# Moving the split of the last expert and the routing work of unit 6 around the last route

### Which function is being tuned?

```python
x = _layernorm(x + attn(x)); x = _layernorm(x + xattn(x, ctx_512))
logits = xt @ router_w + router_b                      # xt: 4096 x 512, router_w: 512 x 8
probs = softmax(logits); gate = max(probs); idx = argmax(probs)
out_all = einsum('th,ehd->ted', xt, expert_w) + expert_b
y = gate[:, None] * take_along_axis(out_all, idx[:, None, None], axis=1)[:, 0]
x = _layernorm(x + y)
```

### What was edited?

On TensorE `sum_before` of unit 6 moves ahead of the last `route`. On ScalarE the exponentials of unit 6 move ahead of the copy that follows the last `route`; those of unit 5 stay in their step but no longer stand behind a split. The two halves of expert 7's split move out of the step of unit 6: the high half behind the exponentials of unit 7, the low half behind the table on VectorE. The amount of work is unchanged.

```diff
                 turn(u)
+                if u == UNITS - 1:
+                    sum_before(UNITS - 2)
                 if u + 1 < UNITS:
                     project(u + 1, 3)
                 route(u)
...
             steps(step)
-            sum_before(UNITS - 2)
             turn_logits(UNITS - 1)
             sum_before(UNITS - 1)
...
+                if u == UNITS - 1:
+                    exponentials(u - 1)
                 act.wait_ge(lt_psum, u + 1)
                 if u:
                     act.wait_ge(l_psum, u)
                 act.activation(logits_t[:, :], ps[0:E, LT_BANK, :], ACT.Copy).then_inc(lt_ready, 1)
-                if u + 1 < UNITS:
+                if u + 1 < E - 1:
                     expert_high(u + 1)
-                if u:
+                if 0 < u < UNITS - 1:
                     exponentials(u - 1)
                 if u + 1 < UNITS:
                     x2_normalise(u + 1)
...
             exponentials(UNITS - 1)
+            expert_high(E - 1)
             act.wait_ge(end_ready, 1)
...
                     residual(u + 1, route)
-                    expert_low(u + 1)
+                    if u + 1 < E - 1:
+                        expert_low(u + 1)
...
+            expert_low(E - 1)
             sorted_low(0)
```

### What does the profiler show before the change?

One profiled execution on the slowest core, in us unless ns is written; L12 is line 12 of the kernel. 1 busy time (PEld: TensorE's weight loads), 2 busy tenths in 40 slices (PEclk: granted clock), 3 DMA queues, 4 the chain that ended last, 5 costly groups with the idle time before them and its releaser, 6 DMA issues. The chain is left out here.

```text
span 3224.7 us, 49393 instructions
## 1 busy us (share of the span) xinstructions
PE 3030.6 (94%) x18302; PEld 1274.2 (40%) x18302; DVE 2085.0 (65%) x4131; ACT 1694.9 (53%) x3271; POOL 1876.7 (58%) x839
## 2 busy tenths in 40 slices
PE   5999999999998999999999999999999999959877
PEld 3444444444443333333333333333333333314344
DVE  5344344344344877777877777787777777707766
ACT  4232232232130576766766676676667667644545
POOL 1010010010002599898989889898998989875657
PEclk8999999999998899999999999999999999979989
DMA  5034034034037375476457547545754754447454
GB/s 199 1 125 134 1 125 134 1 125 134 1 131 189 79 148 117 101 154 128 98 126 149 117 100 154 128 100 125 149 118 98 154 128 99 99 101 252 161 153 130
DMA packets 202402, 384.32 MB, mean 119 GB/s; under 512 B 39229, under 2 KB 115951, under 8 KB 186162
## 3 DMA queue, kind: packets, MB, share of 16 engines
q1 hardware_dynamic: 174818, 227.15, 24.8%
q0 software_dynamic: 26768, 152.95, 21.8%
q10 hardware_dynamic: 576, 1.05, 0.1%
HBM read 166.57 MB, written 98.36 MB: 82 GB/s over the span
## 5 line engine op out<-in xcount | busy, mean ns | idle before, releaser
L975 POOL TENSOR_TENSOR pool_sum<-pool_sum,prob 128x2048 f32<-128x2048 f32 (+2 forms) x352 | 1429.9, 4062 | 180.8 <-ACT prob L1153 155.1
L1181 DVE TENSOR_REDUCE part_cross<-ps_max 128x1 f32<-128x400 f32 (+1 forms) x2048 | 1012.5, 563 | 253.3 <-PE ps_max L1029 252.2
L1153 ACT ACTIVATE prob<-ps_score 128x512 f32<-128x512 f32 (+4 forms) x1984 | 959.7, 573 | 410.7 <-PE ps_score L1044 311.0
L1029 PE MATMUL ps_max<-ks,qs 96*128 96x400 f16 (+5 forms) x2816 | 894.1, 339 | 17.5 <-DMA qs<-qc_scratch 15.3
L1044 PE MATMUL ps_score<-qs,ks 97*128 97x512 f16 (+4 forms) x2432 | 863.2, 365 | 10.6 <-ACT dma_sum L1153 2.9
L1029 PEld LDWEIGHTS ps_max<-ks,qs 96*128 96x128 f16 x2816 | 274.3, 98 | 553.4 <-DVE part_cross L1181 296.1
L1181 DVE TENSOR_REDUCE part_self<-ps_max 128x1 f32<-128x512 f32 (+3 forms) x768 | 376.1, 546 | 125.2 <-PE ps_max L1029 80.3
L1063 PE MATMUL ps_y<-prob,vs 128*32 128x512 f32 (+4 forms) x3968 | 440.8, 557 | 0.0
L1044 PEld LDWEIGHTS ps_score<-qs,ks 97*128 97x128 f16 (+1 forms) x2432 | 239.6, 99 | 263.8 <-ACT prob L1153 117.3
L606 DVE SCALAR_TENSOR_TENSOR strips<-ps,b_heads,strips 128x512 f16<-128x512 f32 (+1 forms) x160 | 111.0, 703 | 196.9 <-ACT strips L512 196.6
L309 POOL TENSOR_TENSOR rstd<-var_eps,minus_half 128x8 f32<-128x8 f32 x4 | 6.7, 1668 | 387.6 <-DVE var_eps L592 387.6
(11 more groups left out here) (262 smaller groups left out, 4285.9 us busy)
## 6 DMA issues: line engine op xcount, KB each, us to landing
dma_sum<-prob POOLq DMA_DIRECT2D x112, 1024.0 KB, 7.6
ks<-kc_scratch SPq DMA_DIRECT2D x51, 400.2 KB, 8.6
rec<-rec_scratch SPq DMA_DIRECT2D x256, 64.0 KB, 2.1
qs<-qc_scratch SPq DMA_DIRECT2D x102, 128.0 KB, 8.1
vs<-vc_scratch SPq DMA_DIRECT2D x17, 768.0 KB
kc_scratch<-strips SPq DMA_DIRECT2D x32, 400.2 KB, 3.4
vc_scratch<-v_out SPq DMA_DIRECT2D x48, 256.0 KB, 2.3
qs<-q_scratch SPq DMA_DIRECT2D x96, 128.0 KB, 4.6
```

The source lines that it names most:

```text
L975: pool.tensor_tensor(total[0:k, :, f:BANK], total[0:k, :, f:BANK], home(s)[0:k, :, f:BANK], ALU.add)\
L1029: last = pe.matmul(bank[:, 0:n_k], qs[a][p][0:HL, c, h, t * P:(t + 1) * P], ks[a][p][0:HL, h, k0:k0 + n_k], start=True, stop=True)
L1153: act.activation(home(s)[0:k, h, f:BANK], ps_score[0:k, n % SCORES, f:BANK], ACT.Exp, scale=SCALE / WEIGHT ** 2).then_inc(prob_ready, 1)
L1181: dve.tensor_reduce(part[a][:, u, i:i + 1], bank[:, 0:n_k], AX.X, ALU.max).then_inc(max_done, 1)
```

### How fast was the old version?

| what | us |
|---|---|
| median of 3 runs (lowest to highest) | 3225.84 (3225.53 to 3226.15) |
| profiled execution, its time / its span | 3226.46 / 3224.7 |
| `route(7)` on TensorE begins, ends | 3051.66, 3057.63 |
| scatters of unit 6 on GpSimd, first and last issue begin | 3060.00, 3063.79 |
| scatters of unit 7 on GpSimd, first and last issue begin | 3065.07, 3068.86 |
| end rows written on VectorE (L1847 begins), pad transfers issued from | 3062.65, 3063.93 |
| first read of a sorted tile issued, its first transpose on TensorE | 3078.91, 3081.72 |

### What was predicted before the run?

One chain of small dependent steps before the first sorted tile was taken to set the end; 2.5, 1.3 and 3.3 us gave about 7.1, with about half of 2.4 for the clock 8.3: 3217.5 us, 8 in 10 between 3213.5 and 3221.0.

### Did it help?

Run time stayed within half a per cent, down by 0.19%.

The changed kernel took 3219.97 us (median of 20 runs, 3218.93 to 3223.47), the kernel before 3225.93 us (20 runs, 3225.02 to 3230.30). The ratio is 0.9981, with a 95% interval of 0.9975 to 0.9987: 5.96 us faster, 0.19%.

What follows compares the result with a forecast made beforehand.

Steps and rivals of the forecast that it cites:

- The split of expert 7's weights held up unit 7's transposes: Ahead of unit 7's transposes: without the split on ScalarE they should start near 3044.7 instead of 3047.20, gaining 2.5 us.
- The last logits waited for unit 6's rows: Behind the last route: with unit 6's rows made during the route, the last logits' transpose gains 1.3 us.
- Unit 6's scatters were in the way of the last landing: Ahead of the first sorted tile: unit 6's scatters land during the route, no longer sharing DMA engines with pads; 3.3 us.
- The moved halves of the split fall into gaps: Before the pads and before the first sorted tile: the moved halves of expert 7's split fall into gaps there.
- the clock's: In the last route: shorter gaps ahead may hold TensorE's clock longer, up to 2.4 us more, about half counted.

### Why the prediction's range held and its likeliest time was 2.5 us low

The main cause of the 5.96 us is that three waits ahead of the first sorted tile became shorter: 2.63 us between the copy of unit 6's logits and the last transposes, 1.13 us between the copy of the last logits and their transpose, and about 2.45 us between the end rows (the row at which each expert's segment ends, which the pads wait for) and the first read of a sorted tile (15.50 in the mean of three profiles of the kernel before, 13.05 in the mean of two after). That is 6.2 us. The medians gave 5.96 us in 20 runs each and 5.7 in a second comparison. Nearly all of the work behind (the 40 sorted tiles) only moved with it: from the first read to the end it took 145.8 us in the first profile before and in the first after.

- *The split of expert 7's weights held up unit 7's transposes: 2.5 us.* Right: 2.63 between the three profiles of before and the two after. With the split moved alone the wait fell from 6.21 to 3.58 us; by its median that kernel gained 2.1 us, with an interval that touches no change.
- *The last logits waited for unit 6's rows: 1.3 us.* Right in mechanism, 1.13 in size: 1.77 us before, 0.64 after, and 0.64 also with the rows moved alone.
- *Unit 6's scatters were in the way of the last landing: 3.3 us.* Right in mechanism, mis-sized: about 2.45 us. The estimate divided a unit's 1 MB by 317 GB/s, as if all of it met the pads. Unit 6's scatters began at 3060.00 and the pads at 3063.93; 135 GB/s were moved in that stretch, so by an estimate from these figures about half of the 1 MB was through before the first pad. From there the DMA engines were the limit (a busy share of 1.01 from 3063.95 to 3068.95 and of 1.06 in the next six us, as recorded). They stayed busy until 12.5 to 13.4 us behind the end rows in the five profiles with these scatters late, and until 10.7 to 11.0 in the three with them early. The stretch to the first read gave 3.25 us in the first pair of profiles, which is the size predicted, but by luck: the profile of before that the prediction read was the longest of three (16.26, 14.90 and 15.35 us). With the scatters held back alone the stretch grew to 14.76 us and the kernel was 2.8 us slower by medians than with the whole change. Without unit 6's scatters ahead of it on GpSimd the last scatter was also issued sooner, 4.1 us behind the end rows in place of 6.2; how much of the 2.45 us is this, and how much the load on the DMA engines, no run separates.
- *The moved halves of the split fall into gaps.* Right for the changed kernel: the high half ran from 3060.91 for 1.89 us and was over as the end rows were written at 3062.76; the low half ran at 3067.24 for 2.29 us, and the first sorted tile was transposed at 3078.56. The gap was narrow: the low half began 0.35 us behind the start of GpSimd's last scatter issue. In the two kernels with unit 6's scatters late it ran beside an issue, which took 2.44 and 2.21 us in place of 0.96.
- *The range of 3213.5 to 3221.0 us* held the 3219.97. The chance of 0.75 for over 0.2% did not go to what came: 0.19%, just within, because the scatters' term and the clock's were counted 2 us too high together, and over 0.2% needed 6.45 us.

One thing stays open. In the first stage, which the change doesn't touch, the four profiled executions of kernels with the row count of unit 6 moved ahead of the last route ran later than the other four (first matmul of the expert stage at 2906.9 to 2907.3 us, against 2903.1 to 2905.3). Most of that is there within the first 25 us: the copy behind the first eight large matmuls began at 21.23 to 22.04 us in these four and at 19.28 to 19.60 in the others, and TensorE's weight loads ahead of it were at first twice as far apart in all of these four and in none of the others. In the first profile after, 4.8 us had been lost against the first before by the copy of unit 6's logits, and 7.9 us were gained from there on. If that start belonged to the changed program, 2.8 us (the mean of 2907.2 less that of the kernel before, 2904.4) should be missing from its median. Of the 6.2 us of the waits 3.4 would be left, which lies below the interval of the measured gain (4.2 to 8.1 us). So chance is the likelier reading, but that all four lie on one side is not explained, and eight profiles do not settle it.

### What carries over to other kernels?

In a chain of dependent steps between two stages, price a reorder by the starts of its own waits: two of the three waits were forecast from one timeline to 0.2 us. A duration that one execution shows at a mean clock between the two levels, or a landing at the far end of its spread, has to be seen in a second profile before it enters a sum. And a transfer that can start during a computation should not be left to share the engines with the last transfers that everything waits for: here that cost about 2.45 us. An instruction that is moved into a gap of its own engine has to be checked against the other engines at work there too.

### What did the runs show of the hardware?

The weight loads of TensorE at the start of two executions, the first of the kernel before, the second of the changed kernel (start us, us, engine, line, operation, tiles, count, idle before):

```profile
16.27 0.19 PEld L327 LDWEIGHTS ps<-x,ctx_in 128*128 128x128 f32 x1 [0.24 <-issue]
16.70 0.19 PEld L327 LDWEIGHTS ps<-x,ctx_in 128*128 128x128 f32 x1 [0.24 <-issue]
```

```profile
16.77 0.34 PEld L327 LDWEIGHTS ps<-x,ctx_in 128*128 128x128 f32 x1 [0.52 <-issue]
17.62 0.34 PEld L327 LDWEIGHTS ps<-x,ctx_in 128*128 128x128 f32 x1 [0.52 <-issue]
...
20.98 0.19 PEld L327 LDWEIGHTS ps<-x,ctx_in 128*128 128x128 f32 x1 [0.46 <-issue]
21.41 0.19 PEld L327 LDWEIGHTS ps<-x,ctx_in 128*128 128x128 f32 x1 [0.24 <-issue]
```

The same weight loads came every 0.43 us in one execution and every 0.85 us in the other until about 20.98 us, although the granted clock stands at 1.00 for both stretches in the records. By the spacing, TensorE ran at half its rate there, for some 5 us; the first group of eight matmuls was done 2.6 us later (first copy behind it at 22.04 against 19.47 us). The Trainium skill, "TensorE: Matmul & The Clock Gate", section "What's actually happening", says that "the default state is throttled, and activity releases the throttle"; the spacing agrees with it, 0.85 and then 0.43 us, and the recorded clock does not. All four profiled executions of kernels with the row count of unit 6 moved ahead began so (the first copy at 21.23 to 22.04 us), and none of the four others did (19.28 to 19.60 us); whether that follows the program or is chance, the runs do not show. Over the eight the start alone thus differed by up to 2.8 us, which is to be kept apart from what a change to a later stage gains.

GpSimd's issue of a scatter, 0.96 us as a rule, took 2.44 us in the kernel with the split moved alone and 2.21 us in the one with unit 6's scatters held. Both issues lay beside the low half of the split on VectorE (from 3064.88 for 2.28 us, and from 3064.97 for 2.29 us) and ended 0.85 and 0.83 us behind it. In the three profiles of the kernel before, where eight scatters met the pads without that instruction, none of the eight took more than 0.98 us. So the slow issue goes with VectorE's instruction, and the pads alone do not make it; no run tests the instruction alone.

The last scatter took 6.0 to 9.2 us to land in the five profiles in which eight scatters met the pads; the median of all scatters in the stage was 3.9 us in the first profile before.
